# Three-part bf16 sums: parts read in place from float32, subtractions moved from GpSimd to VectorE, squares moved from VectorE to ScalarE

## The edit

PE reads the upper 16 bits of each float32 in place, as bf16 with a stride of two, so that no casts are made; a part is thus cut off, not rounded. VectorE makes the two subtractions, into two more float32 copies of the loaded rows, which then have three buffers in place of four; a buffer is loaded again when its sum is done. GpSimd is left with clearing buffers and with the three table operations. ScalarE makes the squares of the normalisations. PE waits for the second layer's weights at slice 20 and not at the start.

```diff
         BEGUN = NG - FIRST_SUM
+        BACKS = 3
         LATE = CHUNKS * BINS - BEGUN
...
         dst_i = sb("dst_i", COLS, I32)
-        back = sb("back", [P, 4, SUM_TILES, ROW])
-        rest = sb("rest", [P, 2, SUM_TILES, MW])
-        part = sb("part", [P, 2, SUM_TILES, PARTS, MW], BF16)
+        back = sb("back", [P, PARTS, BACKS, SUM_TILES, ROW])
+        halves = back[:].bitcast(BF16).rearrange("p r u a (f h) -> p r u a f h", h=2)
         key = sb("key", [P, 2, SUM_TILES], BF16)
...
         tables = sem("tables")
-        back_in = [sem(f"back_in{u}") for u in range(4)]
-        part0_ready = sem("part0_ready")
+        back_in = [sem(f"back_in{u}") for u in range(BACKS)]
+        key_ready = sem("key_ready")
+        first_rest = sem("first_rest")
         rest_ready = sem("rest_ready")
-        part1_ready = sem("part1_ready")
-        part2_ready = sem("part2_ready")
-        key_ready = sem("key_ready")
         node_ready = sem("node_ready")
...
         step = sem("step")
+        centered = sem("centered")
+        squared = sem("squared")
         var_ready = sem("var_ready")
...
                 n = BEGUN + i
-                if i >= 4:
-                    sp.wait_ge(rest_ready, i - 3)
-                    sp.wait_ge(key_ready, i - 3)
+                if i >= BACKS:
+                    sp.wait_ge(sum_ready, i - BACKS + 1)
+                    sp.wait_ge(key_ready, i - BACKS + 1)
                 start = sp.value_load(c["first_row_i"][0:1, n:n + 1], min_val=0, max_val=SORTED_ROWS - CAP)
-                sp.dma_start(back[:, i % 4, :, :].rearrange("p a f -> p (a f)"),
-                             t["sorted_rows"][bass.DynSlice(start, CAP), :].rearrange("(p a) f -> p (a f)", p=P)).then_inc(back_in[i % 4], 16)
-
-            for i in range(4):
+                sp.dma_start(back[:, 0, i % BACKS, :, :].rearrange("p a f -> p (a f)"),
+                             t["sorted_rows"][bass.DynSlice(start, CAP), :].rearrange("(p a) f -> p (a f)", p=P)).then_inc(back_in[i % BACKS], 16)
+
+            for i in range(BACKS):
                 load(i)
...
                              t["wb"].rearrange("(q b) i o -> b i q o", b=2)[half]).then_inc(c["wb_done"], 16)
-            for i in range(4, 12):
+            for i in range(BACKS, 12):
                 load(i)
...
         def pool_all(pool):
-            def rest_of(i):
-                pool.wait_ge(part0_ready, i + 1)
-                if i >= 2:
-                    pool.wait_ge(part2_ready, i - 1)
-                nc.gpsimd.tensor_tensor(rest[:, i % 2, :, :], back[:, i % 4, :, 0:MW], part[:, i % 2, :, 0, :], ALU.subtract).then_inc(rest_ready, 1)
-
-            def last_part(i):
-                pool.wait_ge(part1_ready, i + 1)
-                nc.gpsimd.tensor_tensor(part[:, i % 2, :, 2, :], rest[:, i % 2, :, :], part[:, i % 2, :, 1, :], ALU.subtract).then_inc(part2_ready, 1)
-
             for buffer in (c["wb"], x1T, h1T):
...
             pool.sem_inc(zeroed, 1)
-            for i in range(LATE):
-                rest_of(i)
-                if i >= 1:
-                    last_part(i - 1)
-                if i == 28:
-                    pool.wait_ge(edges_in, 64)
-                    nc.gpsimd.tensor_scalar(c["row_all"][:], c["row_all"][:], float(RELS), None, ALU.mult).then_inc(masked, 1)
-                if i == 32:
-                    pool.wait_ge(masked, 2)
-                    nc.gpsimd.tensor_copy(c["low_all"][:], dst_i[:]).then_inc(tables, 1)
-                if i == 36:
-                    nc.gpsimd.tensor_tensor(c["row_all"][:], c["row_all"][:], rel_i[:], ALU.add).then_inc(tables, 1)
-            last_part(LATE - 1)
+            pool.wait_ge(edges_in, 64)
+            nc.gpsimd.tensor_scalar(c["row_all"][:], c["row_all"][:], float(RELS), None, ALU.mult).then_inc(masked, 1)
+            pool.wait_ge(masked, 2)
+            nc.gpsimd.tensor_copy(c["low_all"][:], dst_i[:]).then_inc(tables, 1)
+            nc.gpsimd.tensor_tensor(c["row_all"][:], c["row_all"][:], rel_i[:], ALU.add).then_inc(tables, 1)
             pool.wait_ge(tables, 2)
...
         def act_all(act):
-            def part0(i):
-                act.wait_ge(back_in[i % 4], i // 4 * 16 + 16)
-                if i >= 2:
-                    act.wait_ge(sum_ready, i - 1)
-                act.activation(part[:, i % 2, :, 0, :], back[:, i % 4, :, 0:MW], ACT.Copy).then_inc(part0_ready, 1)
-
-            def part1(i):
-                act.wait_ge(rest_ready, i + 1)
-                act.activation(part[:, i % 2, :, 1, :], rest[:, i % 2, :, :], ACT.Copy).then_inc(part1_ready, 1)
+            def square(n):
+                act.wait_ge(centered, n + 1)
+                act.activation(sq[:], y[:], ACT.Square).then_inc(squared, 1)
...
             act.wait_ge(zeroed, 4)
-            part0(0)
-            part0(1)
-            part1(0)
             for s in range(LAST_SLICE):
-                if s + 2 < LATE:
-                    part0(s + 2)
-                if s + 1 < LATE:
-                    part1(s + 1)
                 if at(s, 17, 2):
...
                         take_h2(j, h, a)
+                if at(s, 10):
+                    square(at(s, 10)[0] * 2)
+                if at(s, 14):
+                    square(at(s, 14)[0] * 2 + 1)
                 if at(s, 11):
...
                 pe.wait_ge(node_ready, i + 1)
-                pe.wait_ge(part2_ready, i + 1)
+                pe.wait_ge(rest_ready, i + 1)
                 if i >= 2:
...
                 for k in range(SUM_TILES):
-                    last = pe.matmul(ps_sum[i % 2][:, 0:PARTS * MW], in_node[:, i % 2, :, k],
-                                     part[:, i % 2, k, :, :].rearrange("p r f -> p (r f)"), start=(k == 0), stop=(k == SUM_TILES - 1))
+                    last = pe.matmul(ps_sum[i % 2][:, 0:PARTS * MW].rearrange("p (r f) -> p r f", r=PARTS), in_node[:, i % 2, :, k],
+                                     halves[:, :, i % BACKS, k, 0:MW, 1], start=(k == 0), stop=(k == SUM_TILES - 1))
                 last.then_inc(sum_ready, 1)
...
-            pe.wait_ge(zeroed, 4)
-            pe.wait_ge(c["wb_done"], 32)
             for s in range(LAST_SLICE):
+                if s == LEFT + 16:
+                    pe.wait_ge(zeroed, 4)
+                    pe.wait_ge(c["wb_done"], 32)
                 if s < LATE:
...
                 b = (BEGUN + i) % BINS
-                v.wait_ge(back_in[i % 4], i // 4 * 16 + 16)
+                v.wait_ge(back_in[i % BACKS], i // BACKS * 16 + 16)
                 if i >= 2:
                     v.wait_ge(sum_ready, i - 1)
-                v.tensor_scalar(key[:, i % 2, :], back[:, i % 4, :, MW], float(b * P), None, ALU.subtract).then_inc(key_ready, 1)
+                v.tensor_scalar(key[:, i % 2, :], back[:, 0, i % BACKS, :, MW], float(b * P), None, ALU.subtract).then_inc(key_ready, 1)
                 v.wait_ge(key_ready, i + 1)
...
                                 ALU.is_equal).then_inc(node_ready, 1)
+
+            def rests(i):
+                u = i % BACKS
+                v.tensor_tensor(back[:, 1, u, :, 0:MW], back[:, 0, u, :, 0:MW], halves[:, 0, u, :, 0:MW, 1], ALU.subtract).then_inc(first_rest, 1)
+                v.wait_ge(first_rest, i + 1)
+                v.tensor_tensor(back[:, 2, u, :, 0:MW], back[:, 1, u, :, 0:MW], halves[:, 1, u, :, 0:MW, 1], ALU.subtract).then_inc(rest_ready, 1)
...
                     then(v.tensor_scalar(m[:], m[:], 1.0 / H, None, ALU.mult))
-                    then(v.tensor_tensor(y[:], y[:], wide(m[:]), ALU.subtract))
-                    then(v.tensor_tensor(sq[:], y[:], y[:], ALU.mult))
+                    v.tensor_tensor(y[:], y[:], wide(m[:]), ALU.subtract).then_inc(centered, 1)
                 if i == 3:
+                    v.wait_ge(squared, j * 2 + 1)
                     v.tensor_reduce(m[:], sq[:], AX.X, ALU.add).then_inc(var_ready, 1)
...
                     then(v.tensor_scalar(m[:], m[:], 1.0 / H, None, ALU.mult))
-                    then(v.tensor_tensor(y[:], y[:], wide(m[:]), ALU.subtract))
-                    then(v.tensor_tensor(sq[:], y[:], y[:], ALU.mult))
+                    v.tensor_tensor(y[:], y[:], wide(m[:]), ALU.subtract).then_inc(centered, 1)
                 if i == 7:
+                    v.wait_ge(squared, j * 2 + 2)
                     v.tensor_reduce(m[:], sq[:], AX.X, ALU.add).then_inc(var_ready, 1)
...
             find(0)
+            rests(0)
             for s in range(LAST_SLICE):
...
                     find(s + 1)
+                    rests(s + 1)
                 if s == 24:
```

## The program it belongs to

```python
agg = jax.ops.segment_sum(msg, src, num_segments=N)
tot = jax.ops.segment_sum(mj, src, num_segments=N)
agg = agg / jnp.clip(tot, 1e-08, None)[:, None]
x = h + agg
mu = jnp.mean(x, axis=-1, keepdims=True)
var = jnp.mean(jnp.square(x - mu), axis=-1, keepdims=True)
...
x = _layernorm(x + _L0_gnn_ref(...), axis=-1)
...
h1 = jax.nn.relu(jnp.einsum('ni,rij->nrj', inputs, weight1) + bias1)
h2 = jnp.einsum('nrj,rjo->nro', h1, weight2)
```

## Where the time went without the edit

| what | value |
|---|---|
| median of three runs | 9128.12 us |
| the profiled execution: its own time | 9125.67 us |
| its span in the profile | 9123.9 us |
| PE, VectorE, ScalarE, GpSimd busy over the span | 58%, 57%, 25%, 72% |
| first instruction of the changed function, its first sum, its last sum | 4504.28, 4519.36, 4979.29 us |
| DMA between 4520 and 4580 us | 0.43 of the engines' time, 158 GB/s |
| granted PE clock, 4520 to 4580 us, and 4700 to 4800 us | 0.50, 0.96 |

### Profiler output for the unedited kernel

The page is one execution under the profiler, slowest core; times in us unless marked ns, Lnnn a source line. Parts: engine busy times, 40 slices in busy tenths (PEclk is TensorE's granted clock), DMA queues, the critical chain, the costliest instruction groups (busy, mean ns, idle before and its releaser), DMA issues. The chain is left out here.

```text
span 9123.9 us, 165125 instructions
## 1 busy us (share of the span) xinstructions
PE 5249.4 (58%) x47508; PEld 4520.7 (50%) x47508; DVE 5197.4 (57%) x11123; ACT 2253.1 (25%) x5739; POOL 6573.3 (72%) x6686
## 2 busy tenths in 40 slices
PE   3666668888888888888557333333333333333333
PEld 3555557777777777777435333333333333333332
DVE  8766668888888888888588223333222333322333
ACT  0444444444444444444345000000000000000000
POOL 0677777777777777777664677777777777777775
PEclk9888888888888888888679555555555555555555
DMA  3433344444544444445323111111111111111111
GB/s 117 114 104 103 104 107 129 127 129 127 130 129 128 128 128 129 129 127 129 109 90 106 26 20 20 20 20 20 20 20 20 20 20 20 20 20 20 20 20 27
DMA packets 563850, 682.55 MB, mean 75 GB/s; under 512 B 198451, under 2 KB 425419, under 8 KB 562187
## 3 DMA queue, kind: packets, MB, share of 16 engines
q1 hardware_dynamic: 343147, 497.99, 20.7%
q0 software_dynamic: 206848, 162.58, 9.0%
q10 hardware_dynamic: 13728, 20.45, 0.7%
HBM read 565.14 MB, written 115.30 MB: 75 GB/s over the span
## 5 line engine op out<-in xcount | busy, mean ns | idle before, releaser
L801 POOL DMA_INDIRECT sorted_rows<-e_row,e_place x3232 | 3241.3, 1003 | 1245.2 <-issue 976.2
L2120 POOL DMA_INDIRECT e_rows_of<-h_rows,e_turn_row x3232 | 3049.1, 943 | 1046.4 <-issue 893.8
L2170 PE MATMUL e_ps_sum<-e_rows_of,e_same 128*128 128x48 f32 x6464 | 1462.1, 413 | 2591.3 <-DMA e_rows_of<-h_rows,e_turn_row 2591.3
L2170 PEld LDWEIGHTS e_ps_sum<-e_rows_of,e_same 128*128 128x128 f32 x6464 | 1408.9, 330 | 2644.5 <-issue 2644.5
L2193 DVE SCALAR_TENSOR_TENSOR agg<-e_ps_sum,in_first,agg 128x48 f32 x404 | 108.2, 268 | 2827.4 <-PE e_ps_sum L2170 2827.4
L2203 DVE TENSOR_SCALAR e_same<-e_ps_iota,low_all,norm_all 128x128 f32<-128x128 f32 x3232 | 1063.6, 402 | 0.0
L2150 ACT ACTIVATE e_turn_row<-row_all 128x8 int32 x400 | 83.4, 209 | 3912.9 <-DMA e_rows_of<-h_rows,e_turn_row 3912.9
L815 ACT ACTIVATE e_gated<-e_ps_gate,e_cw_adapt,cw_all 128x48 f32<-128x48 f32 x3232 | 957.0, 407 | 45.1 <-DVE e_cw_adapt L948 43.3
L824 ACT ACTIVATE e_type_row<-e_ps_z 119x1024 bf16<-119x1024 f32 x404 | 413.7, 1024 | 2078.2 <-PE e_ps_z L886 2061.4
L872 PE MATMUL e_ps_z<-e_is_high,z_table 104*128 104x512 bf16 x808 | 289.6, 446 | 765.6 <-DVE e_is_high L932 763.6
L917 PE MATMUL e_ps_emb<-e_back,e_in_node 128*128 128x49 f32 x5920 | 710.7, 275 | 0.0
(11 more groups left out here) (210 smaller groups left out, 7429.6 us busy)
## 6 DMA issues: line engine op xcount, KB each, us to landing
e_ids<-ids SPq DMA_DIRECT2D x808, 256.0 KB
e_back<-sorted_rows SPq DMA_DIRECT2D x296, 250.0 KB
e_attr<-in_attr SPq DMA_DIRECT2D x808, 80.0 KB
e_ids<-ids SPq DMA_DIRECT2D x404, 128.0 KB
sorted_rows<-e_row,e_place POOLq DMA_INDIRECT x3232
e_rows_of<-h_rows,e_turn_row POOLq DMA_INDIRECT x3232, 2.4
s_back<-sorted_rows SPq DMA_DIRECT2D x104, 250.0 KB, 2.6
e_window<-window_rows SPq DMA_DIRECT2D x404, 60.8 KB
```

The source lines that it names most:

```text
L801: nc.gpsimd.indirect_dma_start(t["sorted_rows"], bass.IndirectOffsetOnAxis(ap=place[tt.u][:, k:k + 1], axis=0), row[:, tt.u, k, :], None). ...
L2120: nc.gpsimd.indirect_dma_start(rows_of[:, s, k, :], None, t["h2"], bass.IndirectOffsetOnAxis(ap=turn_row[s][:, k:k + 1], axis=0)).then_inc ...
L2170: last = pe.matmul(ps_sum[u % 2][:, 0:H], same[:, u % 2, k, :], rows_of[:, u, k, :], start=(k == 0), stop=(k == TILES - 1))
```

## Expected

The prediction took a cast-and-subtract round trip to bound early slices and VectorE nearly to bound later ones; gains of 25, 20 and about 7 us, less 12 and 4, gave about 36 us: 9092 us, range 9064 to 9120.

## Measured

New time over old: 0.9925, so faster.

The changed kernel takes 9054.37 us, the median of four runs (9051.21 to 9072.27), against 9127.06 us before (9123.23 to 9129.21 in four runs). The ratio is 0.9925, with a 95% interval of 0.9908 to 0.9942: faster by about 73 us, twice the 36 us that were forecast.

The account below looks back on a forecast made before the run.

Parts of the forecast that it names:

- The round trip in the first slices: Twelve early slices: each sum waits for ScalarE's cast and GpSimd's subtraction; ending that gains 2.1 us each, 25 us.
- The first sum 7 us earlier, as it no longer waits for the weights: Start of the function: the first sum, no longer waiting for the weights, begins about 7 us earlier.
- Ninety later slices gain 0.2 us, 20 us in all: Later slices, VectorE nearly the limit: from 4.08 to about 3.9 us with normalisation, some more before slice 24; 20 us.
- The later slices' gain put down to GpSimd leaving them: Later slices: without GpSimd's contention VectorE's multiplication takes 0.56 for 1.33 us, against two added subtractions of about 0.67 us.
- Waits for rows whose loads stand behind the edge tables, 12 us: Row loads queue behind node rows and 6.6 MB of edge tables, with only three buffers: 12 us lost, once.
- GpSimd's three operations on the edge tables, 4 us lost: GpSimd's remaining table operations still slow VectorE once in the changed kernel: 4 us lost.
- The stage's end passes on whole: End of the stage: the gain of about 36 us passes on whole, since the next stage's gathers wait for it.
- The forecast's way to a slower kernel: VectorE's strided subtractions take 1 us, not 0.67: 60 us over 92 slices, time 9150 us; slower was given 0.10.

## Looking back

### Why the direction was right and the size wrong

**Main cause.** The kernel became faster mainly because the next sum no longer waits, through a cast on ScalarE and two subtractions in GpSimd's order, for the sum before it. Swapping two pairs of calls in the kernel before, with nothing else changed, took it from 9123.84 to 9083.76 us: 40 of the 73 us. The rest is told by the changed function's own length in the traces, with one part of the change after the other put in:

| kernel | function, us | step, us |
|---|---|---|
| before | 534.5 | |
| two pairs of calls swapped | 492.9 | -41.6 |
| and squares on ScalarE, PE's wait for the weights late | 472.1 | -20.8 |
| and parts read in place, no casts, three buffers for loaded rows in place of four | 456.3 | -15.8 |
| and the two subtractions on VectorE: the whole change | 464.3 | +8.0 |

The squares are worth some 15 us (put back on VectorE alone, the function took 479.4 us in place of 464.3), and the first sum that no longer waits for the weights 7 us (it starts 7.8 us in, and started 15.1 us in). The steps were measured in this one order and with one trace each, so a step of a few us is not sharp, and each might be worth something else in another order.

**The round trip in the first slices: right.** A slice is one turn of the pipeline and makes one of the function's 104 sums. The prediction read the round trip from the wait of a sum for GpSimd and took 2.1 us from each of twelve slices, 25 us. Slices 1 to 10 fell from 5.05 to 2.70 us, 2.35 us each; one wait of 3.0 us for a load is to be taken off.

**The first sum 7 us earlier, as it no longer waits for the weights: right.** It is 7.3 us.

**Ninety later slices gain 0.2 us, 20 us in all: this is the step that failed.** The function's gain, slice by slice against before, comes to this:

| stretch | gain, us | forecast |
|---|---|---|
| up to the first sum's reduction | 6.8 | 7 |
| slices 1 to 10 | 20.4 | 21 to 25 |
| slice 11: load 13.0 us late, VectorE held 7.7 us | -18.4 | -12 for loads, +2 |
| slices 12 to 24 | 14.0 | some of the 20 |
| slices 25 to 35, with the table operations of both kernels | 13.7 | some of the 20, -4 |
| slices 36 to 103 | 34.5 | 14 (68 times 0.2) |
| after the last sum | -0.7 | 0 |
| sum | 70.3 | 36 |

A later slice gained 0.52 us, from 4.15 to 3.63. The forecast took the slice before as 4.08 us, which was near, and the slice after as 3.9 us of VectorE's work without delays by GpSimd, which was not. The work itself was added up rightly: the lengths of VectorE's instructions in slices 37 to 100 after come to 3.87 us a slice. But the forecast let the overlaps of neighbours cancel against the waits. In the trace after they do not: neighbours overlap by some 0.08 us 4.5 times a slice, 0.37 us, and the waits come to 0.14 us. That leaves 3.63 us. The slices from 12 to 24, which the forecast counted in without a size of their own, gained 1.07 us each.

The reading of the slice before had a second fault, which the size of 4.08 us hides. It was not bound by VectorE's own work, although VectorE was busy for 95% of it: with the order of calls swapped alone, and the same instructions, it fell to 3.90 us, VectorE's busy time from 3.94 to 3.79 us and its idle time from 0.21 to 0.12. Part of the busy time was delay by GpSimd, as in the multiplication of 1.33 us, so a busy VectorE was not yet a limit.

**The later slices' gain put down to GpSimd leaving them: wrong as a reason.** The prediction saw rightly that a 0.56 us multiplication takes 1.33 us beside GpSimd, and that two subtractions on VectorE cost 0.67 us each. It counted both, and what they left was small, but it did not ask what the change would give without the move. With GpSimd making two subtractions a slice for nobody beside the change, VectorE's slices grew by 1.35 us; the same two subtractions cost VectorE 1.33 us. With the subtractions put back on GpSimd, and nothing waiting on the round trip, the kernel took 9044.92 us, no slower than the change.

**Waits for rows whose loads stand behind the edge tables, 12 us: right in size**, 13.0 us once, and 3.0 us for another load near the start. The prediction gave no working for its 12 us, so the nearness may be luck.

**GpSimd's three operations on the edge tables, 4 us lost: wrong.** They hold VectorE for 16.8 us in the changed kernel; but before, they had cost some 16 us, so next to nothing is lost on them. The forecast looked for their cost only after the change, and there it was four times the 4 us.

**The stage's end passes on whole: right**, 70 us in the function and 73 us in the medians. The forecast's way to a slower kernel, a subtraction of 1 us because one operand is read at a stride, did not happen: 0.66 and 0.67 us.

### What to carry to other kernels

When each slice waits a fixed time for a piece from another engine, look at what stands ahead of that piece in that engine's own order before moving any work: here two swapped pairs of calls gave 40 us of the 73. A VectorE that is 95% busy beside GpSimd is not shown to be the limit, since its busy time holds its delays; and what GpSimd's work costs VectorE (1.35 us a slice) is to be set against what the same work would take on VectorE (1.33 us) before it is moved. Where a change has several parts, measure them one on top of the other: one of them can cost time, as the move to VectorE did here by some 8 us. Price a one-off operation in both kernels, not only in the one to come.

### What the runs showed of the hardware

VectorE's operation can be held until a long GpSimd one ends: an operation on 10 elements (the key), 0.17 us elsewhere, took 7.83 us and ended 0.03 us after GpSimd's 8.41 us multiplication (4566.61 + 7.83 = 4574.44, 4566.00 + 8.41 = 4574.41). Operations with two inputs in SBUF were held (1.46 us for 0.67, 0.79 for 0.21, with GpSimd subtracting for nobody). The reductions, with one input, were not, whether they read PSUM (0.30 us beside GpSimd) or SBUF, as this row of the kernel before shows, which lies within GpSimd's instruction and keeps the 0.55 us that it takes without GpSimd:

```profile
4759.22 1.40 POOL L1580 TENSOR_TENSOR s_part<-s_rest,s_part 128x490 bf16<-128x490 f32 x1
...
4759.71 0.55 DVE L1775 TENSOR_REDUCE s_m<-s_y 128x8 f32<-128x384 f32 x1
```

GpSimd is held in turn. With the subtractions put back on GpSimd, its second one took 1.68 us where it started 0.01 us after VectorE's 0.83 us comparison, and the first one, beside the held key, 1.00 us:

```profile
4520.10 0.83 DVE L1714 TENSOR_TENSOR s_in_node<-s_key,s_nodes 128x1280 bf16<-128x1280 bf16 x1
4520.11 1.68 POOL L1577 TENSOR_TENSOR s_back<-s_back 128x490 f32<-128x490 f32 x1
```

The Trainium skill, "GPSIMD Engine Reference", Specifications, says that GpSimd shares its SBUF interfaces with VectorE and contends with instructions that have two SBUF inputs or run in a two-port mode. The trace agrees on the first kind; for the key, which has one tensor input, no row shows the mode that it ran in.

PE reads bf16 at a stride of two elements, as the upper halves of float32 in three planes of 49, at no cost at a granted clock of 0.50 (1.2 GHz): ten matmuls of 147 columns take 1.42 us either way. At 0.97 to 0.98, near the upper level of 2.4 GHz, they take 0.94 us so and 0.86 us from packed parts. The runs do not tell the stride and the three planes apart. Nothing waits for the 0.08 us here: VectorE, busy for 96% of these slices, is idle for no more than 0.04 us at a time in slices 37 to 100.
